# Cross-attention block on one core: the values visited every second step, four key tiles at a time, with nine-column value tiles and three steps of probabilities held

**Profile.** The page is one execution under the profiler, slowest core; times in us unless marked ns, Lnnn a source line. Parts: engine busy times, 40 slices in busy tenths (PEclk is TensorE's granted clock), DMA queues, the critical chain, the costliest instruction groups (busy, mean ns, idle before and its releaser), DMA issues.

```text
span 505.7 us, 9939 instructions
## 1 busy us (share of the span) xinstructions
PE 450.9 (89%) x3788; PEld 271.7 (54%) x3788; DVE 367.5 (73%) x811; ACT 278.4 (55%) x572; POOL 58.7 (12%) x161
## 2 busy tenths in 40 slices
PE   2644696989999999999999999999999999999596
PEld 1413254435545555666665556666655566666386
DVE  4422877658888889888788898897888987732276
ACT  1520333647767766566556665665566656667121
POOL 2670140001000110000000100000001000000000
PEclk9875878789999999999999999999999999999689
DMA  6569845923403404040403140404031400000000
GB/s 245 184 135 256 277 141 172 256 45 53 87 25 64 91 8 86 2 85 3 86 2 87 21 86 2 87 1 86 1 86 24 86 2 1 1 2 1 21 2 10
DMA packets 21019, 36.83 MB, mean 73 GB/s; under 512 B 2274, under 2 KB 12975, under 8 KB 20844
## 3 DMA queue, kind: packets, MB, share of 16 engines
q1 hardware_dynamic: 20508, 34.56, 28.0%
q0 software_dynamic: 464, 1.64, 1.2%
HBM read 28.13 MB, written 7.80 MB: 71 GB/s over the span
## 4 chain that ended last, share of the span: by engine, by line
PE 71%; DMA 9%; DVE 7%; SPq 4%; issue 4%; POOL 3%; ACT 2%; POOLq 0%; DVEq 0%; ACTq 0%
PE pv_bank L990 19%; PE max_bank L972 10%; PE max_bank L954 9%; PE up_bank L1022 9%; PE score_bank L972 7%; PE score_bank L954 5%; PE down_bank L1030 5%; DMA ctx_in<-ctxT 4%; DMA queries<-q_parts 3%; DVE chunk_max L708 3%; PE score_bank L878 1%; DMA k_parts<-late 1%; SPq L364 1%; PE score_bank L1022 1%; DVE late L807 1%
## 5 line engine op out<-in xcount | busy, mean ns | idle before, releaser
L708 DVE TENSOR_REDUCE chunk_max<-max_bank 128x1 f32<-128x512 f32 (+1 forms) x264 | 170.4, 663 | 41.7 <-PE max_bank L954 40.0
L572 ACT ACTIVATE probs<-max_bank 128x512 f32<-128x512 f32 x230 | 133.8, 597 | 62.0 <-PE max_bank L972 62.0
L572 ACT ACTIVATE probs<-score_bank 128x512 f32<-128x512 f32 x154 | 92.0, 598 | 44.8 <-PE score_bank L972 44.7
L954 PE MATMUL max_bank<-keys,queries 72*128 72x512 bf16 (+1 forms) x324 | 100.6, 347 | 17.9 <-issue 13.9
L708 DVE TENSOR_REDUCE chunk_max<-score_bank 128x1 f32<-128x512 f32 (+1 forms) x152 | 100.7, 663 | 12.3 <-PE score_bank L954 11.3
L990 PE MATMUL pv_bank<-probs,value_t 128*32 128x256 f32 x1536 | 104.5, 390 | 1.2 <-ACT probs L572 1.2
L972 PE MATMUL max_bank<-queries,keys 75*128 75x256 bf16 (+1 forms) x498 | 96.9, 277 | 0.5 <-DVE chunk_max L708 0.5
L972 PE MATMUL score_bank<-queries,keys 75*128 75x256 bf16 (+1 forms) x334 | 65.4, 277 | 4.1 <-DMA queries<-neg_rows 3.7
L972 PEld LDWEIGHTS max_bank<-queries,keys 75*128 75x128 bf16 (+1 forms) x498 | 43.1, 101 | 47.0 <-issue 15.4
L990 PEld LDWEIGHTS pv_bank<-probs,value_t 128*32 128x32 f32 x1536 | 40.7, 110 | 46.4 <-issue 23.0
L1022 PE MATMUL up_bank<-late,w 128*128 128x256 f32 x216 | 57.9, 391 | 0.0
(11 more groups left out here) (137 smaller groups left out, 343.6 us busy)
## 6 DMA issues: line engine op xcount, KB each, us to landing
keys<-k_parts SPq DMA_DIRECT2D x48, 300.2 KB
ctx_in<-ctxT SPq DMA_DIRECT2D x4, 800.5 KB, 11.4
k_parts<-split SPq DMA_DIRECT2D x6, 400.2 KB, 4.9
k_parts<-late SPq DMA_DIRECT2D x6, 400.2 KB, 11.6
queries<-q_parts SPq DMA_DIRECT2D x16, 144.0 KB
w<-w1T SPq DMA_DIRECT2D x1, 2048.0 KB, 7.8
q_parts<-probs SPq DMA_DIRECT2D x9, 192.0 KB, 4.5
w<-mask SPq DMA_DIRECT2D x2, 800.5 KB, 9.2
```

Source lines behind the costliest of these rows:

```text
L572: nc.scalar.activation(probs[:, s % (2 * QH), :], ring[ring_bank["scores", n]][:, :], ACT.Exp, scale=SCALE).then_inc(probs_ready, 1)
L708: nc.vector.reduce_max(dst, src, axis=AX.X).then_inc(chunk_used, 1)
L954: last = nc.tensor.matmul(dst, queries[q][0:ROWS, j, t * P:(t + 1) * P], keys[q][0:ROWS, j, c * BANK:c * BANK + CW[c]], start=True, stop=n ...
```

**Starting point.**

- runs: 505.9, 509.3, 511.98 us
- profiled execution: 507.67 us, of which 505.7 us is the span from the first to the last instruction
- mean granted TensorE clock: 0.944 of full speed
- TensorE busy: 450.9 us (89% of the span); its weight loads 271.7 us
- VectorE busy: 367.5 us (73%)
- ScalarE busy: 278.4 us (55%)
- GpSimd busy: 58.7 us (12%)
- chain of work that ended last: TensorE 71%, of this L990 (the visits) 19%; DMA 9%, VectorE 7%

**Task.**

```
Q, K, V = split_heads(layernorm(x) @ W_Q), split_heads(ctx @ W_K), split_heads(ctx @ W_V)
score = einsum('bhqd,bhkd->bhqk', Q, K) / sqrt(8)
attn  = softmax(where(mask == 0, -1e9, score))
x = x + tanh(g_xattn) * (merge(einsum('bhqk,bhkd->bhqd', attn, V)) @ W_T)
h = einsum('td,eid->tei', layernorm(x), w1)        # 8 experts, 256 + 256 rows
x = x + tanh(g_ffn) * einsum('tei,ehi,te->th', h[..., 256:] * silu(h[..., :256]), w2, top2 weights)
```

**Modification.** The visits of a unit go to slots 9, 17 and 25, four key tiles each, and the tail tile stays in slot 2 of the next unit: four visits instead of seven. `probs` holds three steps instead of two, and the waits of the exponentials count by three. The value tiles are nine columns wide instead of 32; the zeros, and the setting to zero at the start, go. Scores, chunks, exponentials and everything else keep their places.

```diff
+HW = DH + 1
+HELD = 3
+VISIT = 4
...
-    at = [QH * (t // 2) + QH + 1 for t in range(KT - 1)] + [SLOTS + 2]
+    at = [VISIT // 2 * QH * (t // VISIT + 1) + 1 for t in range(KT - 1)] + [SLOTS + 2]
...
-        value_t = [sb(f"value_t{i}", [P, KT, QH, VW], FP32) for i in range(2)]
-        probs = sb("probs", [P, 2 * QH, 2 * S], FP32)
+        value_t = [sb(f"value_t{i}", [P, KT, QH, HW], FP32) for i in range(2)]
+        probs = sb("probs", [P, HELD * QH, 2 * S], FP32)
...
-                        nc.gpsimd.memset(value_t[i][:, :, :, :], 0.0).then_inc(const_ready, 1)
-                    pool.wait_ge(const_ready, 5)
-                    for i in range(2):
-                        nc.gpsimd.memset(value_t[i][:, :, :, DH:DH + 1], 1.0).then_inc(const_ready, 1)
+                        nc.gpsimd.memset(value_t[i][:, :, :, DH:HW], 1.0).then_inc(const_ready, 1)
...
-                    pool.wait_ge(const_ready, 7)
+                    pool.wait_ge(const_ready, 5)
...
-                    elif t < 2:
-                        hold(act, pv_done, KT * (u - 1) + 2 * (STEPS - 1 - 2 + t + 1))
+                    elif t < HELD:
+                        hold(act, pv_done, KT * (u - 1) + 2 * (STEPS - 1 - HELD + t + 1))
                     else:
-                        act.wait_ge(pv_done, KT * u + 2 * (t - 1))
+                        act.wait_ge(pv_done, KT * u + 2 * (t - HELD + 1))
...
-                    nc.scalar.activation(probs[:, s % (2 * QH), :], ring[ring_bank["scores", n]][:, :], ACT.Exp,
+                    nc.scalar.activation(probs[:, s % (HELD * QH), :], ring[ring_bank["scores", n]][:, :], ACT.Exp,
...
-                            p = probs[:, QH * (kt // 2 % 2) + j, (kt % 2) * S:(kt % 2 + 1) * S]
+                            p = probs[:, QH * (kt // 2 % HELD) + j, (kt % 2) * S:(kt % 2 + 1) * S]
...
-                        last = nc.tensor.matmul(pv_bank[VW * j:VW * (j + 1), 0:S], value_t[q % 2][0:w, kt, j, :], p,
+                        last = nc.tensor.matmul(pv_bank[VW * j:VW * j + HW, 0:S], value_t[q % 2][0:w, kt, j, :], p,
```

**After the run.** Faster: a run takes 0.66% less time than it did.

The changed kernel takes 503.84 us (median of 16 runs, 501.83 to 505.68), the kernel before in the same session 507.9 (16 runs, 505.5 to 514.35). The ratio is 0.9934, with a 95% interval of 0.9915 to 0.9954: 0.7% or 3.4 us faster, less than the 1% named as what can be told from no change, though the interval leaves out 1. (Ratios here compare the fast executions of either kernel alone and are not the quotients of the medians beside them, which differ by 4.1 us.) The time lies inside the range of 494 to 507.5.

A forecast was written before the change was run, and what follows sets the result against it. TensorE's order was taken to bound the attention, VectorE close behind. Terms 1.1 + 1.65 - 5.0 - 3.0 - 2.8 - 1.3 = -9.35 took the profiled 507.67 to 498.3, or 500 against the median; range 494 to 507.5.

The forecast's parts named there:

- Price of a visit: On TensorE, each visit costs 0.24 us whatever it holds; 48 left out give 11.5 us if nothing else answers.
- The ring in units without experts: Units 1 to 3: VectorE's 0.60 a slot against TensorE's 0.44 paces long bursts, +0.55 each, +1.65 in all.
- Unit 0: TensorE waits for keys until 103.36, then two more tiles follow at the lower clock: +1.1, bounds -0.7 and +2.8.
- Units with experts: Seven units (5 to 7, 9 to 11, 13): each of three long bursts keeps its 0.24, -5.0; bounds 0 and -5.5.
- Rival 1: VectorE binds with experts too, gating ahead of chunks; each of 21 long bursts loses 0.60: 517.6 us, chance 0.12.
- rival 2: The gain is given back: bursts with experts and the tail units come out even, 508 us, chance 0.18.
- Tail units: Units 4, 8, 12: save 0.72, lose some 0.45, win back waits; about -1.0 each, -3.0 in all.
- Units 14 and 15: Few or no chunks, so the ring does not bind: visits save 1.4, waits for exponentials 1.4, together -2.8.
- Nine columns: Narrower first weight load in each of 64 visits saves about 0.02: -1.3, bounds 0 and -1.5.

The follow-up runs named there:

- single: The kernel before with one key tile in each visit, 13 visits a unit instead of seven: 602.73 us, ratio 1.1861 to the kernel before.
- mixed: The changed kernel with visits of two tiles in the units of batch 0, four in the rest: 503.91 us, ratio 0.9867 to the kernel before.
- after: The changed kernel, first profiled execution: 505.11 us, with the granted clock low for 3.4 us in unit 13.
- after_again: The changed kernel once more, no edit: 503.07 us, ratio 0.9921 to the kernel before; its profiled execution took 502.59 us.
- mixed_late: Groups of two in batch 0 and four elsewhere, with the output's transposes and scaling at slot 9 instead of 8: 502.8 us, ratio 0.9881 to the kernel before.
- half_after: The changed kernel with VectorE's maxima reading only half of each chunk: 492.5 us, ratio 0.9668 to the kernel before.
- proj_late: The changed kernel with the output projection of units 4, 8 and 12 at slot 15 instead of 14: 505.93 us, ratio 0.9963 to the kernel before.
- nine_columns: The kernel before with value tiles nine columns wide and nothing else changed: 506.8 us, ratio 0.9949 to the kernel before.
- four_wide: The changed kernel with the visits' matmuls 32 columns wide again: 505.15 us, ratio 0.9932 to the kernel before.
- tuned_14: The changed kernel with two-tile visits in batch 0 and q = 1, later batches' output transposes at slot 9 for q = 2, 3: 498.65 us, ratio 0.9787.
- tuned: As tuned_14, but with the projection at slot 15 instead of 14: 500.61 us, ratio 0.9825 to the kernel before.

**Why the prediction was right and wrong.**

**Price of a visit: right.** Forecast 0.24, measured 0.22 from the rows of single and 0.23 on average in its units 6 to 8. The Trainium skill, TensorEngine Tiling (Array Packing), section Key Properties, says that a change of the tiling mode drains TensorE. The 0.10 between a chunk and a visit agrees with that; that section of the Trainium skill gives no price. Four tiles took 1.85, forecast 1.86.

**The ring in units without experts: right.** +0.46 a unit with the width included, forecast +0.55 - 0.08, and in the right bursts (+0.11, +0.29 and +0.06 against +0.15, +0.31 and +0.09, without the width). Shown by the waits in slots 18 to 25 of unit 1, by the spacing of 0.60, and by mixed, where groups of two give 19.29 again. One point of the count is off: in slots 18 to 25, with the transposes between them, the waits begin at the sixth scores (129.65), not at the fourth.

**Unit 0: the mechanism right, the size off, and the total luck,** +0.31 against +1.0 (113.9 less 112.87 is 1.03, which the prediction rounds up to 1.1). The visit behind the wait takes 3.53 at the lower level, in after from 103.56 to 107.09, and the long burst behind it 6.27. From the end of the wait to the end of the unit it is 11.20 in after and 11.82 in after_again against 9.51, so 1.69 and 2.31 more, not 1.0. But the keys came earlier than in the earlier trace rows, by chance as far as is known: the wait ends at 102.16 in after and at 101.36 in after_again, against 103.36.

```profile
102.16 0.61 PE L954 MATMUL max_bank<-keys,queries 72*128 72x512 bf16 x1 [5.12 <-DMA queries<-q_parts]
...
103.56 3.60 PE L990 MATMUL pv_bank<-probs,value_t 128*9 128x256 f32 x32
107.09 0.47 PE L972 MATMUL score_bank<-queries,keys 75*128 75x256 bf16 x2
```

**Units with experts: the step that failed,** -1.69 against -5.56. It read "So nearly nothing waits, and each of the three long bursts keeps its 0.24". That was worked out for slots 10 to 17 and carried over to the two others. Slots 10 to 17 became 0.21 or 0.22 shorter, as counted, and slots 18 to 25 0.20 to 0.36. Slots 0 to 9 became longer instead, by 0.05 or 0.06 in units 6, 7, 10 and 11 and by 0.60 in units 5, 9 and 13: the whole 3.9 us that these units lack, 2.6 of it in the last three.

In units 5, 9 and 13 VectorE binds. The timeline of TensorE in unit 5, scores of slot 8 and of slot 10, before (slot 0 starts at 192.64):

```profile
199.30 0.39 PE L972 MATMUL score_bank<-queries,keys 75*128 75x256 bf16 x2
...
202.37 0.39 PE L972 MATMUL score_bank<-queries,keys 75*128 75x256 bf16 x2
```

And in after (slot 0 at 193.97), with two rows of VectorE:

```profile
200.38 0.39 PE L972 MATMUL score_bank<-queries,keys 75*128 75x256 bf16 x2 [0.77 <-DVE chunk_max L708]
...
204.29 0.39 PE L972 MATMUL score_bank<-queries,keys 75*128 75x256 bf16 x2
```

```profile
195.82 0.17 DVE L788 TENSOR_TENSOR first_hot<-iota_f,top_f 128x16 f32<-128x16 f32 x1
...
199.64 0.68 DVE L708 TENSOR_REDUCE chunk_max<-score_bank 128x1 f32<-128x512 f32 x1
```

Between these two rows VectorE works out the weights of the experts (L788 to L797, 195.82 to 197.28), which only the units with q = 1 hold, takes three maxima and gates a tile; the maximum at 199.64 frees the bank for slot 8. It is busy with no gap above 0.05 from 194.62 to 204.00, and before the change from 192.41 to 202.92. So leaving out the visit at slot 5, 1.10 us, brings the scores of slot 8 only 0.25 nearer to the start of the unit (6.41 behind it against 6.66), and the two tiles then cost 0.84 more at slot 9 (3.91 from slot 8 to slot 10 against 3.07): +0.60.

In the other four units, read in unit 6, slot 8 does come 1.10 earlier (6.21 behind the start of the unit against 7.31), and 0.85 of that goes to the two tiles. The rest is lost in a wait of the output's transposes. The timeline of VectorE in after, slots 3 to 9 of unit 6:

```profile
224.90 0.42 DVE L807 SCALAR_TENSOR_TENSOR late<-late,up_bank 128x256 f32<-128x256 f32 x1 [0.46 <-ACT late L593]
225.35 0.42 DVE L811 TENSOR_TENSOR late<-late,up_bank 128x256 f32<-128x256 f32 x1
225.69 0.68 DVE L708 TENSOR_REDUCE chunk_max<-score_bank 128x1 f32<-128x512 f32 x1
226.29 0.68 DVE L708 TENSOR_REDUCE chunk_max<-max_bank 128x1 f32<-128x512 f32 x1
226.89 0.60 DVE L818 SCALAR_TENSOR_TENSOR x<-down_bank,combine,x 128x128 f32<-128x128 f32 x2
227.41 0.68 DVE L708 TENSOR_REDUCE chunk_max<-score_bank 128x1 f32<-128x512 f32 x1
228.00 1.27 DVE L708 TENSOR_REDUCE chunk_max<-max_bank 128x1 f32<-128x512 f32 x2
```

From 224.90 on, gating, five maxima and the addition of an expert's result (L818, which the count had left out) follow each other with no gap, and with the next tile's gating behind them it goes on to 231.0. Between the visits at slots 25 and 9 there are three expert ups (219.85, 223.41 and 227.99) to be gated; slots 10 to 17, the burst that was counted, hold two (232.56, 236.03). The output's transposes (227.74 in the fence of TensorE above) go into down_bank, which L818 reads until 227.49; they start 0.49 behind their chunk (227.25) instead of 0.22 before (226.99, 227.21). The profile names no releaser; that it is this wait is shown by mixed_late, where the transposes a slot later give these units 0.25 back.

So in one burst of three VectorE takes what TensorE saves. Rival 1 has the engine right, and in units 5, 9 and 13 by coincidence also the size (0.60): what stands ahead of the chunk there is the weights of the experts besides the gating, and it is one burst of three, not every one; in the other units the burst comes out even, as in rival 2. half_after shows that it is VectorE's time: with shorter maxima slots 3 to 9 of unit 6 give up 0.65, and of the seven units only 5, 9 and 13 do not get their 0.72. What the Trainium skill, TensorEngine Tiling (Array Packing), section PSUM Bottleneck, says, that tiling does not speed up the emptying of PSUM, was weighed in the prediction for these units. It bears on them in that one burst: there VectorE, which empties the chunks' banks, sets the time. The average of 84% did not show it, and the timeline of that burst in the kernel before would have.

**Tail units: the sign right, the size off,** -1.35 against -3.24. 1.4 of the difference is a slip in the sum: the 0.45 that slots 3 to 17 lose "like the others" is what remains there (0.31 and 0.15) when the two visits saved have been counted, so the prediction counts their 0.48 a second time in each of the three units. Without that it is -1.8. Slots 18 to 25 became 0.89 to 1.00 shorter, forecast 0.99: slot 19's wait of 0.98 for GpSimd is gone in full (188.09 above has no bracket). Slots 3 to 17 became 0.49 longer, close to 0.46, but slots 10 to 17 for another reason than the ring (6.37 to 6.73): the old visit at slot 13 (180.64 to 181.65 before) had covered ScalarE's copy of the heads between slot 12's transposes and slot 14's projection, and the prediction did not name that cover. The copy before:

```profile
181.03 0.37 ACT L609 COPY late<-up_bank 128x256 f32<-128x256 f32 x1
```

proj_late shows the wait, and that what is won by taking it away is lost again at slot 19.

**Units 14 and 15: right in the sum,** -2.95 against -2.96, in part by luck: slots 0 to 9 of unit 14 come out even for the same wait as in unit 6, and unit 15 gives 1.84. The visit of unit 15 that answers to the earlier trace rows stands at slot 25 and waits for nothing:

```profile
464.37 1.91 PE L990 MATMUL pv_bank<-probs,value_t 128*9 128x256 f32 x32
```

**Nine columns: right,** 0.02 a visit from nine_columns and four_wide. The loads, answering to the earlier trace rows:

```profile
L990 PEld LDWEIGHTS pv_bank<-probs,value_t 128*9 128x9 f32 x1536 | 38.0, 92 | 47.4 <-issue 12.4 <-ACT probs L572 4.9 <-ACT probs_tail L575 1.3
```

92 ns for nine columns against 110 for 32. The difference, 18 ns, is what a visit as a whole gains, so of its loads one is open, as the prediction has it.

**The rest.** Against the forecast the experts' units lack 3.9 us and the tail units 1.9, unit 0 gives 0.7 more: 5.1 together, which leaves the 4.3 of the table. The ratio says 3.4, the medians 4.1. The fall of the clock is a part of that in some executions: it costs the unit 1.6 (28.47 against 26.85) and is in one of the two profiles of the changed kernel. How many of the timed runs have it can't be said, since the runs without a profile show no units.

**What to carry to other kernels.**

When long operations are gathered into fewer groups, count every burst between two groups against the engine that empties its banks, with that burst's own extra work (here the weights of the experts and the addition of a result); the average share of the stretch hides the one burst without slack, and one burst worked out does not stand for the others. A long operation that is moved away had also covered the latency of chains across engines (here a copy between a transpose and the matmul that reads it): list what lay under it. Where only some stretches can use the larger groups, give each stretch its own size: that, with the output's transposes a slot later in some units (tuned_14), gave 2.1% where one size for all gave 0.7%.

**What the runs showed of the hardware.**

With one tile a visit (single) the granted clock stayed at 0.50, the 1.2 GHz level, from 84 to 278 us although TensorE had work in 194.00 of 194.00 us; units 1 to 3 took 37.27 instead of 19.42. The clock was 1.00 from 279 on, where the experts' tiles had come in. What in that pattern held it down stays open.

The falls in the changed kernel and its variants came in slots 8 and 9 of units with q = 1 (unit 13 in after, 9 in mixed, 5 and 13 in mixed_late), behind the longest wait of the scores' weights; in tuned they were in slots 18 to 25 of units 8 and 12, with q = 0. after_again, four_wide and proj_late, with groups of four in units with q = 1 as well, show none. The weight loads at slot 8 in after, in units 5 and 13:

```profile
200.38 0.11 PEld L972 LDWEIGHTS score_bank<-queries,keys 75*128 75x128 bf16 x2 [1.16 <-DVE chunk_max L708]
...
400.25 0.11 PEld L972 LDWEIGHTS max_bank<-queries,keys 75*128 75x128 bf16 x2 [1.16 <-DVE chunk_max L708]
```

The clock is at 0.51 from 400.80 to 404.20. But unit 5 of the same execution, with the same wait of 1.16, keeps its clock at 1.00, so the wait is not the whole cause; the rest stays open. tuned_14, which has groups of two in these units, shows no fall in its one profile; that it never has one is not shown.
